# Other places in the engines' orders for low parts, statistics, dots and gate evictions in a graph attention and gated-unit kernel

## The edit

On VectorE the low part of each half of the sums (`g_lo_half` of layer 0) follows an `out_half` directly, and the statistics (`norm1`) move from ahead of it into layer 1; the dots move from layer 1 to layer 2 in two parts; `n_input` of the second half of layer 0 is taken in two parts with `lo_half` between, and away and edge tiles change places. On ScalarE the score tile's evictions (`probT_tile`) stand at other places between hn, r, z and n of layer 0, and `h_tiles` comes later. GpSimd's `rstd1` moves to layer 1. On TensorE `probT_tile(a, 0)` goes ahead of the last `h_back`, the first gates of layer 0 take hn and z ahead of r with a split wait for the output sums, `h_back(b, 0, 0)` goes ahead of the ps_in product, and `h_back(b, 0, 1)` stands four products later.

```diff
@@ -326,6 +326,6 @@
             def body(b, par, attend, prepare):
-                if prepare:
-                    rstd1(b + 2)
                 for l in range(L - 1):
                     z_times_h(b, l, 0)
+                    if prepare and l == 1:
+                        rstd1(b + 2)
                     z_times_h(b, l, 1)
@@ -482,6 +482,6 @@
                 if attend:
+                    probT_tile(a, a_par, 0)
+                hnb_half(b, 0, 0)
+                if attend:
                     exp_tile(a, 1)
-                hnb_half(b, 0, 0)
-                if attend:
-                    probT_tile(a, a_par, 0)
                 r_gate(b, 0, 0)
@@ -493,6 +493,4 @@
                 if attend:
-                    probT_tile(a, a_par, 1, [0])
+                    probT_tile(a, a_par, 1)
                 r_gate(b, 0, 1)
-                if attend:
-                    probT_tile(a, a_par, 1, [1])
                 z_gate(b, 0, 1)
@@ -507,4 +505,2 @@
                     leaky_tile(a, a_par, 4)
-                if prepare:
-                    h_tiles(b + 2, par, 0)
                 if attend:
@@ -525,5 +521,2 @@
                     leaky_tile(a, a_par, 6)
-                if prepare:
-                    h_tiles(b + 2, par, 1)
-                if attend:
                     exp_tile(a, 6)
@@ -541,2 +534,4 @@
                     leaky_tile(a, a_par, 7)
+                if prepare:
+                    h_tiles(b + 2, par, 0)
 
@@ -553,2 +548,4 @@
                 g_hi_half(b, 2, 1)
+                if prepare:
+                    h_tiles(b + 2, par, 1)
                 if attend:
@@ -633,2 +630,6 @@
             def dots(b, par):
+                dots_ej(b)
+                dots_ei(b, par)
+
+            def dots_ej(b):
 
@@ -639,7 +640,12 @@
                     dve.wait_ge(ej_ps, b)
-                for k, dst in ((1, ej_col), (0, ei[par])):
-                    for t in range(T):
-                        last = dve.scalar_tensor_tensor(dot[:, k, t, :], h_nat[par][:, t, :], 1.0, w_rep[:, k, :], ALU.mult,
-                                                        ALU.mult, accum_out=dst[:, t:t + 1])
-                    last.then_inc(e_done, 1)
+                dots_of(b, b % 2, 1, ej_col)
+
+            def dots_ei(b, par):
+                dots_of(b, par, 0, ei[par])
+
+            def dots_of(b, par, k, dst):
+                for t in range(T):
+                    last = dve.scalar_tensor_tensor(dot[:, k, t, :], h_nat[par][:, t, :], 1.0, w_rep[:, k, :], ALU.mult,
+                                                    ALU.mult, accum_out=dst[:, t:t + 1])
+                last.then_inc(e_done, 1)
 
@@ -726,2 +732,6 @@
             def n_input(b, l, c):
+                r_times_hn(b, l, c)
+                add_in(b, l, c)
+
+            def r_times_hn(b, l, c):
 
@@ -730,2 +740,6 @@
                 dve.scalar_tensor_tensor(pre[c][:], tr[c][:], 1.0, hnb[c][:], ALU.add, ALU.mult).then_inc(rh_done, 1)
+
+            def add_in(b, l, c):
+
+                n = b * QS + 2 * l + c + 1
                 dve.wait_ge(rh_done, n)
@@ -804,2 +818,3 @@
                 away_tile(1, 1, 0)
+                away_tile(1, 1, 1)
 
@@ -812,4 +827,3 @@
                     out_half(b - 1, a_par, 0)
-                if attend:
-                    away_tile(a, a_par, 1)
+                g_lo_half(b, 0, 0)
                 if b > 0:
@@ -818,8 +832,4 @@
                     scores(a, 1)
-                if prepare:
-                    norm1(b + 2, par)
-                g_lo_half(b, 0, 0)
                 g_lo_half(b, 0, 1)
                 if attend:
-                    edge_tile(a, a_par, 0)
                     away_tile(a, a_par, 2)
@@ -827,12 +837,14 @@
                 n_input(b, 0, 0)
+                new_h(b, 0, 0)
+                if attend:
+                    edge_tile(a, a_par, 0)
+                r_times_hn(b, 0, 1)
+                lo_half(b, 0, 0)
+                add_in(b, 0, 1)
                 if attend:
                     edge_tile(a, a_par, 1)
-                new_h(b, 0, 0)
-                if attend:
+                new_h(b, 0, 1)
+                if attend:
+                    away_tile(a, a_par, 3)
                     edge_tile(a, a_par, 2)
-                n_input(b, 0, 1)
-                lo_half(b, 0, 0)
-                new_h(b, 0, 1)
-                if attend:
-                    away_tile(a, a_par, 3)
 
@@ -840,4 +852,4 @@
                 if attend:
+                    scores(a, 3)
                     edge_tile(a, a_par, 3)
-                    scores(a, 3)
                     away_tile(a, a_par, 4)
@@ -852,2 +864,4 @@
                 n_input(b, 1, 0)
+                if prepare:
+                    norm1(b + 2, par)
                 new_h(b, 1, 0)
@@ -857,4 +871,2 @@
                     scores(a, 6)
-                if prepare:
-                    dots(b + 2, par)
                 if attend:
@@ -878,2 +890,4 @@
                 g_lo_half(b, 2, 1)
+                if prepare:
+                    dots_ej(b + 2)
                 if attend:
@@ -881,3 +895,5 @@
                 if prepare:
+                    dots_ei(b + 2, par)
                     away_tile(b + 2, par, 0)
+                    away_tile(b + 2, par, 1)
                 if attend:
@@ -1030,4 +1046,4 @@
                 n = b * QS + 2 * l + c + 1
-                if l == 0 and c == 0:
-                    pe.wait_ge(out_done, b * 2 + 1)
+                if l == 0 and c == 0 and b > 0:
+                    pe.wait_ge(out_done, b * 2)
                 h = part_of_h(b, l, c)
@@ -1043,2 +1059,6 @@
                     pe.wait_ge(tr_done, n - 1)
+                if l == 0 and c == 0:
+                    product(ps_z[:], whh(1), h, True, False)
+                    if b > 0:
+                        pe.wait_ge(out_done, b * 2 + 1)
                 product(ps_r[:], whh(0), h, True, False)
@@ -1046,3 +1066,4 @@
                     pe.wait_ge(tz_done, n - 1)
-                product(ps_z[:], whh(1), h, True, False)
+                if l > 0 or c == 1:
+                    product(ps_z[:], whh(1), h, True, False)
 
@@ -1071,2 +1092,4 @@
                 product(ps_z[:], of_g(1), g, False, True).then_inc(z_ps, 1)
+                if l == 0 and c == 1:
+                    h_back(b, 0, 0)
                 if c == 1:
@@ -1105,4 +1128,5 @@
                     neighbours(b, par, l, 0, 0)
+                    neighbours(b, par, l, 0, 1, range(0, TH // 2))
                     h_back(b, l - 1, 1)
-                    neighbours(b, par, l, 0, 1)
+                    neighbours(b, par, l, 0, 1, range(TH // 2, TH))
 
@@ -1127,3 +1151,2 @@
                 gates_g(b, 0, 1)
-                h_back(b, 0, 0)
                 if attend:
```

More of the change, by code:

```diff
@@ L482, in body @@
                 if attend:
-                    exp_tile(a, 1)
+                    probT_tile(a, a_par, 0)
                 hnb_half(b, 0, 0)
                 if attend:
-                    probT_tile(a, a_par, 0)
+                    exp_tile(a, 1)
                 r_gate(b, 0, 0)
@@ L827, in body @@
                 n_input(b, 0, 0)
+                new_h(b, 0, 0)
[4 more added lines that the diff above has]
+                add_in(b, 0, 1)
                 if attend:
                     edge_tile(a, a_par, 1)
-                new_h(b, 0, 0)
-                if attend:
-                    edge_tile(a, a_par, 2)
-                n_input(b, 0, 1)
-                lo_half(b, 0, 0)
                 new_h(b, 0, 1)
@@ L837, in body @@
                     away_tile(a, a_par, 3)
+                    edge_tile(a, a_par, 2)
                 lo_half(b, 0, 1)
                 if attend:
+                    scores(a, 3)
                     edge_tile(a, a_par, 3)
-                    scores(a, 3)
                     away_tile(a, a_par, 4)
```

## The computation

```python
h = relu(layernorm(x))
Wh = h @ W                                   # attention
e = leaky(Wh @ a1 [:, None] + Wh @ a2 [None, :])
x = x + elu(softmax(where(adj > 0, e, -9e15)) @ Wh)
h = relu(layernorm(x))
for i in range(3):                           # gated layers
    m = h @ weight[i]
    g = einsum("st,sd->td", adj != 0, m)
    ir, iz, in_ = split(g @ w_ih.T + b_ih); hr, hz, hn = split(h @ w_hh.T + b_hh)
    r, z = sigmoid(ir + hr), sigmoid(iz + hz)
    n = tanh(in_ + r * hn)
    h = (1 - z) * n + z * h
x = x + h
```

## Baseline

| | before |
|---|---|
| time, median of 3 runs | 689.54 us (689.53 to 690.48) |
| profiled execution: time / span | 689.75 us / 687.9 us |
| granted TensorE clock, mean | 0.984 of full speed |
| PE busy | 623.6 us (91%) |
| DVE busy | 539.0 us (78%) |
| ACT busy | 451.9 us (66%) |
| POOL busy | 255.4 us (37%) |

### One profiled run, no edit

How to read it: one execution, slowest core, us unless ns; L and a number is a source line. 1 busy time by engine, 2 the same in 40 slices (tenths; PEclk the granted TensorE clock), 3 DMA queues, 4 the chain that set the end, 5 groups by cost and what they waited for, 6 DMA issues and landing times.

```text
span 687.9 us, 8791 instructions
## 1 busy us (share of the span) xinstructions
PE 623.6 (91%) x2845; PEld 458.4 (67%) x2845; DVE 539.0 (78%) x1234; ACT 451.9 (66%) x777; POOL 255.4 (37%) x263
## 2 busy tenths in 40 slices
PE   2686999998999899998999989998999999999995
PEld 2465776676686676776766766766767776767774
DVE  4767998599876998779985998769987699648545
ACT  2784787477874778566875778647785677554443
POOL 1203544246241461525432453414715234413440
PEclk9799899999999999999999999999999999999998
DMA  6521131023202132022410132021320122001001
GB/s 222 183 93 62 62 121 32 33 61 123 92 31 92 33 123 92 15 79 61 146 39 32 62 123 92 30 81 44 122 93 6 56 87 67 1 1 30 1 1 30
DMA packets 28669, 47.39 MB, mean 69 GB/s; under 512 B 1672, under 2 KB 19408, under 8 KB 28624
## 3 DMA queue, kind: packets, MB, share of 16 engines
q1 hardware_dynamic: 28624, 46.84, 21.0%
HBM read 42.60 MB, written 4.23 MB: 68 GB/s over the span
## 4 chain that ended last, share of the span: by engine, by line
PE 55%; DVE 26%; ACT 8%; issue 5%; POOL 5%; DMA 1%; DVEq 0%; ACTq 0%; POOLq 0%
PE ps_x L970 14%; PE ps_g L1008 10%; PE ps_x L951 6%; DVE score L665 5%; DVE zh L757 3%; ACT score L389 3%; PE ps_r L1017 2%; DVE zh L764 2%; PE ps_z L1018 2%; PE ps_z L1017 2%; PE ps_r L1019 2%; PE ps_r L1018 2%; PE ps_z L1019 2%; DVE hkT L751 2%; DVE nn L744 2%
## 5 line engine op out<-in xcount | busy, mean ns | idle before, releaser
L1008 PE MATMUL ps_g<-edges,h_hi 128*128 128x512 f32 x384 | 157.7, 411 | 10.6 <-DVE h_lo L773 9.2
L1008 PE MATMUL ps_g<-edges,h_lo 128*128 128x512 f32 x384 | 152.2, 396 | 0.0
L389 ACT ACTIVATE score<-score,nmax 128x1024 f32<-128x1024 f32 x64 | 73.8, 1153 | 48.1 <-DVE nmax L665 47.1
L970 PE MATMUL ps_x<-probT,h_nat 128*128 128x512 f32 x224 | 98.9, 594 | 0.0
L1008 PEld LDWEIGHTS ps_g<-edges,h_hi 128*128 128x128 f32 x384 | 73.1, 190 | 29.0 <-DVE h_lo L773 12.8
L665 DVE CUSTOM_DVE_ANT_0 score<-score,away 128x1024 f32<-128x1024 f32 x64 | 86.6, 1353 | 7.3 <-ACT score L383 6.5
L300 POOL TENSOR_SCALAR tz<-tz 128x512 f32<-128x512 f32 x32 | 24.6, 769 | 172.9 <-ACT tz L430 172.9
L275 POOL TENSOR_SCALAR rstd<-mv 128x4 f32<-128x4 f32 (+1 forms) x24 | 9.9, 412 | 199.4 <-DVE mv L707 146.9
L1008 PEld LDWEIGHTS ps_g<-edges,h_lo 128*128 128x128 f32 x384 | 73.2, 191 | 14.0
L396 ACT ACTIVATE probT<-ps_x 128x512 f32<-128x512 f32 x128 | 70.9, 595 | 17.2 <-PE ps_x L951 17.1
L951 PE MATMUL ps_x<-ident,score 128*128 128x128 f32 x512 | 71.0, 281 | 11.4 <-ACT score L389 10.0
(11 more groups left out here) (136 smaller groups left out, 1331.5 us busy)
## 6 DMA issues: line engine op xcount, KB each, us to landing
adj_in<-in_adj SPq DMA_DIRECT2D x64, 512.0 KB, 3.3
x_nat<-in_x SPq DMA_DIRECT2D x8, 512.0 KB, 4.3
ej<-ej_kept_at SPq DMA_DIRECT2D x8, 512.0 KB, 3.4
out<-nn SPq DMA_DIRECT2D x16, 256.0 KB, 2.3
probT<-in_L_gnn_weight SPq DMA_DIRECT2D x1, 192.0 KB
probT<-in_L_gnn_w_ih SPq DMA_DIRECT2D x1, 192.0 KB
probT<-in_L_gnn_w_hh SPq DMA_DIRECT2D x1, 192.0 KB
ej_kept_at<-ej_row SPq DMA_DIRECT2D x8, 4.0 KB
```

The costliest lines, as they stand in the source:

```text
L389: act.activation(score[t % U][:], score[t % U][:], ACT.Exp, bias=nmax[:, t:t + 1], scale=-1.0, accum_out=rowsum[:, t:t + 1]).then_inc(exp_ ...
L970: last = pe.matmul(bank_of("agg", c, par)[:], h_nat[par][:, j, :], probT[:, j, :], start=(j == 0), stop=(j == T - 1))
L1008: last = pe.matmul(ps_g[c][:], part[:, s, :], edges[par][:, s, cols(c)], start=(s == 0 and part is h_hi), stop=(s == T - 1 and part is h_lo))
```

## Expected

TensorE, busy 91% of the span, was taken to bound the kernel. Terms gave 2.6 us in each of five batches, 13 us, plus 2 in the first and seventh: 15 us, 674.5 us; forecast 675.5 us, range 670 to 684 us.

## Measured

The kernel now needs 1.6% less time.

| | before | after |
|---|---|---|
| time, median | 689.53 us (689.47 to 690.48, 4 runs) | 678.67 us (678.01 to 679.08, 4 runs) |
| span of the profiled execution | 687.9 us | 676.8 us |
| granted TensorE clock, mean | 0.984 | 0.985 |
| PE / DVE / ACT / POOL busy | 623.6 / 539.0 / 451.9 / 255.4 us | 622.0 / 530.6 / 450.3 / 250.1 us |
| PE / DVE busy share | 91% / 78% | 92% / 78% |

The ratio is 0.9838 with a 95% interval of [0.9821, 0.9855]: the change made the kernel faster by 10.9 us. The forecast was 675.5 us in a range of 670 to 684 us.

A forecast was written before the change was run, and what follows sets the result against it.

The forecast's parts named there:

- TensorE's wait for g_lo: Layer 0: with the statistics moved to layer 1, under the attention product, TensorE's 1.6 us wait goes.
- The new order: Layer 0: transposes minus 0.9 us, hn and z first minus 0.2, earlier state sums about 0.7 back, later h_back plus 0.5.
- score transposes that fill the wait for the last layer's state: Around layer 0: score transposes of about 1 us fill most of the 1.2 us hkT wait, minus 0.9 us.
- starting the gates with hn and z: Layer 0: starting with hn and z takes the 0.3 us wait for the output sum, minus 0.2 us.
- earlier state sums: Layer 0: the earlier state sums give back about 0.7 us per steady batch.
- transposes that come four products later: Layer 0: h_back later leaves four products, 0.9 us, to cover the second half's h_hi and h_lo, plus 0.5 us.
- The 1.0 us wait for h_lo of the first half: Layer 0: the 1.0 us h_lo wait stays, as the state chain still runs through transposes, h_hi and h_lo.
- The first and the seventh batch: Both batches keep part of the layer 0 waits and gain 2 us together.
- The dots in layer 2: The 3.5 us of dots go into VectorE's gaps of 2.69 and 2.25 us, overrunning by about 0.3 us.
- The feared miss of the first gap: Layer 2: later h_nat makes dots miss it, att and x1 slip 3.4 us, giving 695 us; any slowdown had chance 0.07.

## Afterwards

### Why the prediction was right in its direction and range, and 3 us off in its size

**The main cause.** Most of the 10.9 us was gained because 2.2 us of layer statistics left the stretch of each batch in which VectorE had no room. Around layer 0 of the kernel before VectorE was busy 33.80 of 34.90 us. With the preparation of the next graph (the statistics among it) moved to layers 1 and 2 and every other order as before, the kernel took 679.16 us; with the full change 678.67 us; before, 689.53 us. With the statistics cut to one node tile of eight in their old place, and nothing else changed, 1.8 us of work left each batch, a steady batch fell by 1.8 us, and the kernel took 679.04 us. The rest of the change, without the move of the preparation, took 689.69 us, as long as the kernel before.

**TensorE's wait for g_lo, put at 1.6 us less per batch: the size was near, the reason not.** The prediction took this wait for VectorE's low part of the sums, behind the statistics, as what is paid, and named TensorE as what bounds the kernel. With the preparation moved alone just this wait went, and a steady batch fell from 80.40 to 78.53 us, 1.9 us. With the statistics moved only behind g_lo, the wait went too, a wait of 1.9 us for the new state came in its place, and the kernel took 691.64 us. The wait was the place where VectorE's lateness showed and not its price. That 1.6 us came near is in part luck: what was paid is the statistics' own time ahead of the new state.

**The new order, put at about 1.3 us less per batch besides the g_lo wait: mis-sized.** The prediction gave 0.9 us for score transposes that fill the wait for the last layer's state, 0.2 for starting the gates with hn and z, 0.7 for earlier state sums, and took back 0.5 for transposes that come four products later. The single waits did go about as told: the wait for the last layer's state fell from 1.2 to 0.4 us, that for the output sums (0.3 us) vanished, and h_lo of the second half cost 0.6 us. The 1.0 us wait for h_lo of the first half, which the prediction kept, vanished as well. (It kept it partly since ScalarE's second exponential "now stands ahead of r"; that exponential stood ahead of r before, and only changed places with hn and an eviction.) What was not seen, and so put at nothing, is a new wait of 1.1 us for the second half's hkT. With it, these waits add up to 2.5 us before and 2.1 us after, and a steady batch is 0.45 us shorter than with the preparation moved alone (78.53 and 78.08 us). In the whole kernel the medians show 0.5 us of it (679.16 and 678.67 us), no more than the spread of either's runs. In the traces the new order gains 0.4 to 0.5 us in each of six steps between landmarks and loses about 0.6 us each ahead of the first and behind the last.

**The first and the seventh batch, put at 2 us together: nothing.** Up to the first attention product of the loop the two kernels took 102.43 and 102.39 us. TensorE did not wait for g_lo in the first batch before the change (from 60 to 110 us it waited 3.0 us for h0, 1.8 for h_lo and 0.2 for a score tile). Still there was something to be had: with the statistics cut to one tile this product came at 100.55 us, with the preparation moved alone at 101.83 us. In the changed kernel waits of 1.1 us for the second half's hkT and 1.2 us for a score tile stand in this stretch. These are single executions, with mean clocks of 0.92 to 0.96 there, so the parts are not told apart.

The step that holds the seventh batch's layer 0 took 78.15 us before and 78.12 us after, but it does not hold the same work. Before, it has no statistics; after, it has those of the last graph, in layer 1 of the sixth batch. VectorE's share shows it: 136 instructions and 64.73 us busy before, 153 and 65.65 us after, the sixteen instructions of one graph's statistics among them. That step in the kernel before (length, then PE, PEld, DVE, ACT and POOL with their instructions, granted clock, DMA share, GB/s):

```profile
504.55:582.70 78.15, 75.61 (x350) 55.39 (x350) 64.73 (x136) 54.33 (x94) 28.35 (x28) 1.00 0.18 59
```

The other traces part the two effects. With the order alone the step took 77.78 us, with the preparation alone 78.54 us. So the order gains about 0.4 us here, and the preparation in its new places costs about 0.4 us. A steady batch adds up in the same way: 2.25 us less without statistics in layer 0 (80.40 to 78.15 us), 0.4 more for them and the rest of the preparation in the new places, 0.45 less by the order, 2.3 us in all.

The last batch lost 0.5 us, which the prediction had not counted. Its waits on TensorE add up to 7.2 us before and 7.1 us after, so they don't explain it. It comes with the new order: from the last landmark to the end the four traces with the old order of layer 0, that with the preparation moved alone among them, took 105.14 to 105.24 us, the three with the new order 105.39 to 105.72 us. What in it costs this stays open.

**The dots in layer 2, put at 0.3 us: about right.** They went into VectorE's gaps, and the attention's att began 34.88 us after the start of the batch's first attention product (336.64 to 371.52 us) where it had been 34.52 us before (343.63 to 378.15 us): 0.36 us later. TensorE shows no wait from 331.5 to 375 us. The 0.4 us that the moved preparation costs in a batch is of this size too, but no run moved the dots alone. The feared miss of the first gap did not come: the first eight dots began at 364.44 us, 0.6 us after the start of the g_lo ahead of them.

**How the new state of the second half comes late.** In the trace of the changed kernel the subtraction that forms hkT takes 0.69 us for the first half and 1.66 us for the second. VectorE's timeline, 317 to 327 us:

```profile
318.21 0.69 DVE L765 TENSOR_TENSOR hkT<-zh,nn 128x512 f32<-128x512 f32 x1
...
323.69 1.66 DVE L765 TENSOR_TENSOR hkT<-zh,nn 128x512 f32<-128x512 f32 x1
```

GpSimd's timeline in the same stretch:

```profile
323.20 1.60 POOL L315 TENSOR_TENSOR hT_lo<-hkT,hT_hi 128x512 fp32r<-128x512 f32 x1
```

GpSimd works until 324.80 us, and VectorE's instruction, begun at 323.69, ends 0.55 us later. In the kernel before the same instruction took 0.98 us. The Trainium skill, "SBUF — State Buffer", section "Who interferes with whom", says that a VectorE instruction with two inputs in SBUF contends with a GpSimd instruction that reads SBUF, and that the port pair which they share is an exclusive lock; this trace agrees, with 1.66 against 0.69 us. No run took GpSimd's instruction away, so what it costs the kernel is not shown. With the second half's sum for n put ahead of the first half's h_lo, the wait for this hkT fell from 1.1 to 0.5 us, another of 0.6 us for h_lo came, and the time stayed (678.82 us).

The full engine's busy time holds more of this. Around layer 0 of the kernel before, these three VectorE instructions, for example, began while GpSimd was at work on a tile of 128x512:

```profile
311.70 1.67 DVE L764 SCALAR_TENSOR_TENSOR zh<-tz,zh 128x512 f32<-128x512 f32 x1
...
331.80 1.77 DVE L649 TENSOR_SCALAR away<-adj_in 128x1024 bf16<-128x1024 int32 x1
...
334.69 2.31 DVE L665 CUSTOM_DVE_ANT_0 score<-score,away 128x1024 f32<-128x1024 f32 x1
```

The same instructions took 0.69, 0.68 and 1.22 us elsewhere in that stretch. The three are 3.2 us longer together, and this counts as busy in the 33.80 us. Not every instruction that begins so is longer: the h_lo at 329.11 us took 0.68 us beside a GpSimd product.

### What to carry to other kernels

Ask of each stretch, not of the whole span, which engine has no room: VectorE, busy 78% of the span against TensorE's 91%, was at 97% against 88% where the change acted (the Trainium skill, "Perfetto Trace Analysis", section "Optimization Strategy", says that the most contended engine can change from one regime of a kernel to another, and this trace agrees). Another engine's wait in such a stretch tells who was late. Here it was paid off only when work left the full engine's stretch; exchanging calls inside it mostly picked the next wait. Where the loop's last turns leave out the work in question, compare them with the steady turns first: 78.15 against 80.40 us gave 2.25 us for the statistics in their old place, where the change gained 2.3 us. What the work costs in its new place (0.4 us here) is not in that difference; here another gain of about that size made up for it.

### What the runs showed of the hardware

VectorE's subtraction of two tiles of 128x512 (f32) took 0.69 us with GpSimd idle and 1.66 us when it began 0.49 us behind a GpSimd subtraction of 1.60 us on a tile of that size.
